# A decoder layer on one core: three of four delta sums on TensorE, and GpSimd's corrections spread through the first batch

**Profile.** One profiled execution on the slowest core, in us unless ns is written; L12 is line 12 of the kernel. 1 busy time (PEld: TensorE's weight loads), 2 busy tenths in 40 slices (PEclk: granted clock), 3 DMA queues, 4 the chain that ended last, 5 costly groups with the idle time before them and its releaser, 6 DMA issues.

```text
span 423.5 us, 5836 instructions
## 1 busy us (share of the span) xinstructions
PE 353.9 (84%) x1860; PEld 210.6 (50%) x1860; DVE 253.9 (60%) x442; ACT 209.4 (49%) x488; POOL 241.2 (57%) x226
## 2 busy tenths in 40 slices
PE   8797768977797787877869486999999999999972
PEld 3453345634465344643535242566666666666541
DVE  2979998898868896699789675121212222222124
ACT  4677866778876797848773100322322222212103
POOL 3079999999778978688789304133322333321214
PEclk9999596988989897996899798999999999999987
DMA  8040011161124301161008930111111111111062
GB/s 210 11 103 3 25 52 43 51 229 52 25 74 159 113 30 42 59 200 51 25 26 290 373 133 21 30 50 46 43 38 51 50 51 38 49 39 37 26 211 99
DMA packets 29455, 34.47 MB, mean 81 GB/s; under 512 B 4074, under 2 KB 23826, under 8 KB 29426
## 3 DMA queue, kind: packets, MB, share of 16 engines
q1 hardware_dynamic: 24770, 26.36, 19.6%
q0 software_dynamic: 2208, 6.03, 4.8%
q10 hardware_dynamic: 2448, 1.71, 1.5%
HBM read 28.92 MB, written 5.18 MB: 80 GB/s over the span
## 4 chain that ended last, share of the span: by engine, by line
PE 37%; DVE 5%; POOL 4%; ACT 4%; DMA 2%; issue 2%; DVEq 0%; POOLq 0%; ACTq 0%
PE psS L1632 19%; PE psD L1651 5%; PE psO L1651 4%; PE psD L1642 2%; PE psT L1392 1%; PE psT L1627 1%; PE psS L1473 1%; POOL experts L511 1%; DMA c_rows<-z_out 1%; ACT probT L731 1%; POOL rstd L500 1%; DVE u_sb L1144 1%; DMA delta<-x_rows,row_in 1%; PE psS L1689 1%; ACT experts L693 1%
## 5 line engine op out<-in xcount | busy, mean ns | idle before, releaser
L1632 PE MATMUL psS<-experts,delta 128*128 x184 | 86.5, 593 | 0.5 <-ACT delta L822 0.5
L511 POOL TENSOR_TENSOR experts<-experts,c_rows 128x1024 f32<-128x1024 f32 x31 | 73.3, 2364 | 21.2 <-DVE experts L988 20.6
L988 DVE TENSOR_TENSOR_SCAN experts<-experts,psD 128x512 f32<-128x512 f32 x64 | 74.3, 1202 | 0.1
L576 POOL DMA_INDIRECT z_out<-delta,row_out x23 | 22.7, 988 | 88.5 <-ACT delta L836 88.5
L1218 DVE COPY u_sb<-psD 128x512 f32<-128x512 f32 x23 | 15.9, 691 | 68.7 <-PE psD L1642 68.7
L693 ACT ACTIVATE experts<-delta,A_sb 128x255 f32<-128x255 f32 x128 | 54.7, 519 | 0.8 <-DVE du L933 0.8
L1392 PE MATMUL psT<-ident,probs_at 128*128 128x128 f32 x192 | 36.7, 323 | 19.4 <-ACT probT L731 19.4
L976 DVE TENSOR_TENSOR psD<-du,psD 128x512 f32<-128x512 f32 x64 | 41.5, 687 | 13.1 <-PE psD L1350 13.1
L1632 PEld LDWEIGHTS psS<-experts,delta 128*128 128x128 f32 x184 | 33.1, 190 | 24.3 <-issue 23.3
L1392 PEld LDWEIGHTS psT<-ident,probs_at 128*128 128x128 f32 x192 | 26.4, 166 | 30.1 <-ACT probT L731 28.3
L731 ACT COPY probT<-psT 128x512 f32<-128x512 f32 x48 | 28.1, 585 | 22.6 <-PE psT L1392 21.0
(11 more groups left out here) (241 smaller groups left out, 597.3 us busy)
## 6 DMA issues: line engine op xcount, KB each, us to landing
c_rows<-c_dram SPq DMA_DIRECT2D x32, 256.0 KB, 3.3
experts<-in_L_ffn_w_gate_dram SPq DMA_DIRECT2D x8, 512.0 KB, 5.9
experts<-in_L_ffn_w_up_dram SPq DMA_DIRECT2D x8, 512.0 KB, 6.9
experts<-in_L_ffn_w_down_dram SPq DMA_DIRECT2D x8, 512.0 KB, 7.9
x_in<-in_x_dram SPq DMA_DIRECT2D x4, 256.0 KB, 4.9
x_rows<-x_sb SPq DMA_DIRECT2D x4, 256.0 KB, 2.4
probs_at<-z_out SPq DMA_DIRECT2D x4, 256.0 KB, 5.0
c_rows<-z_out ACTq DMA_DIRECT2D x4, 256.0 KB, 6.2
```

The lines of the kernel that those rows point to most:

```text
L511: pool.tensor_tensor(states[:, g % ST], states[:, g % ST], c_rows[:, g % CR].rearrange("p n (o s) -> p n o s", o=1).broadcast_to([P, 2, HA ...
L988: dve.tensor_tensor_scan(states[:, g % ST, n].rearrange("p h s -> p (h s)"), dA[:, g % DA, n].rearrange("p h s -> p (h s)"), psD[:, n, :], ...
L1632: ins = pe.matmul(psS[:, bank, :], xgT[:, s % 2, k, :], gate_up_of(bass.ds(e, 1), i)[:, k, :], start=(k == 0), stop=(k == FC - 1))
```

**Starting point.**

- median of 3 runs: 423.34 us (422.63 to 424.5)
- the profiled execution's own time: 425.43 us
- its span: 423.5 us
- busy: TensorE matmul / VectorE / ScalarE / GpSimd: 84% / 60% / 49% / 57% of the span

**Computes.**

```python
delta = softplus(einsum('er,brl->bel', dt_proj_w, dt_lo) + dt_proj_b[None, :, None])
A = -exp(A_log)
def step(state, xs):                        # 256 steps, 16 states per channel
    d_t, B_t, C_t, u_t = xs
    state = state * exp(d_t[..., None] * A) + (d_t * u_t)[..., None] * B_t[:, None, :]
    return state, einsum('ben,bn->be', state, C_t)
```

**Modification.** Batches 1 to 3 get their delta from TensorE: two matmuls with the identity add the corrected part and the logarithm in a PSUM bank (psO for batch 1, psT for 2 and 3), and VectorE copies the sum out and multiplies it by u. GpSimd corrects batches 0 and 1 and splits the first half of B and C ahead of its first product; the corrections of batches 2 and 3 stand behind its steps 3 and 4 of batch 0, and the second split behind step 5. VectorE takes the sums in steps 1, 6 and 7. Some early work of TensorE and VectorE changes places, and nine filler matmuls go.

```diff
+        def delta_bank(b):
+            return psO[:] if b == 1 else psT[:]
 @@ SyncE
-                    if m == 6:
+                    if m == (6 if b else NP - 1):
                         if b == 0:
                             sp.wait_ge(du_rdy, B)
+                            sp.wait_ge(bc_rdy, TH)
 @@ GpSimd
-            for th in range(TH):
-                split_bc(th)
-            for b in range(B):
+            split_bc(0)
+            for b in range(BH):
                 fix_log(b)
...
                         multiply_c(NP * b + m)
                     if m == 1 and b > 0:
                         gate_output(b - 1)
+                    if b == 0 and BH <= m - 1 < B:
+                        fix_log(m - 1)
+                    if m == 5 and b == 0:
+                        pool.wait_ge(y_sum, sums(m + 1))
+                        split_bc(1)
 @@ VectorE
+            def take_sum(b):
+                dve.wait_ge(delta_sum, b)
+                bank = halves(delta_bank(b))
+                dve.tensor_copy(delta[:, b], bank)
+                dve.tensor_tensor(du[:, b], bank, u_sb[:, b], ALU.mult).then_inc(du_rdy, 1)
...
             take_bc(1)
-            take_wT(2)
             take_first_q()
             positive_part(1)
+            take_wT(2)
             take_wT(3)
...
-                    if 0 < g < B:
-                        finish_delta(g)
+                    if g == 1:
+                        take_sum(1)
+                    if g == 6:
+                        take_sum(2)
...
                         residual(b)
+                        if b == 0:
+                            take_sum(3)
 @@ TensorE
+            def sum_delta(b):
+                pe.wait_ge(fixed_rdy, b + 1)
+                pe.wait_ge(log_rdy, b // BH + 1)
+                if b == 1:
+                    pe.wait_ge(v_rdy, 1)
+                else:
+                    pe.wait_ge(psT_taken, taken[("prob", 3 * GROUPS - 1) if b == 2 else ("oT", 0)])
+                bank = halves(delta_bank(b))
+                pe.matmul(bank, ident[:], delta[:, b], start=True, stop=False)
+                pe.matmul(bank, ident[:], of_batch(e_log, b), start=False, stop=True).then_inc(delta_sum, 1)
...
             project_u(1)
+            project_dt(1)
             project_qk(0, 0, 1, psO, q_ps)
             transpose_w(2)
-            project_dt(1)
...
                     if g == 0:
-                        keep_warm(14, psT[:])
+                        keep_warm(5, psT[:])
+                        sum_delta(1)
...
                     elif m == 5:
+                        if b == 0:
+                            sum_delta(2)
...
                         project_out(b)
+                        if b == 0:
+                            sum_delta(3)
```

More of the change, by code:

```diff
@@ L305, in decoder_layer @@
                  "ctxT_ps ctxT_rdy ssmT_ps ssmT_rdy proj_ps tap_rdy conv_rdy u_rdy xdbl_ps half_rdy dt_rdy bc_hi_rdy bc_rest_rdy bc_rdy "
-                 "c_stored delta_ps abs_rdy relu_rdy exp_rdy log_rdy fixed_rdy du_rdy A_rdy D_rdy pick_rdy mask_rdy ones_rdy wT_ps wT_rdy wvo_rdy "
+                 "c_stored delta_ps delta_sum abs_rdy relu_rdy exp_rdy log_rdy fixed_rdy du_rdy A_rdy D_rdy pick_rdy mask_rdy ones_rdy wT_ps wT_rdy wvo_rdy "
                  "b_ps b_used dA_rdy scanned pair_rdy hC_rdy skip_rdy y_sum last_ps folded gated_rdy gatedT_ps "
@@ L314, in decoder_layer @@
          ctxT_ps, ctxT_rdy, ssmT_ps, ssmT_rdy, proj_ps, tap_rdy, conv_rdy, u_rdy, xdbl_ps, half_rdy, dt_rdy, bc_hi_rdy, bc_rest_rdy, bc_rdy,
-         c_stored, delta_ps, abs_rdy, relu_rdy, exp_rdy, log_rdy, fixed_rdy, du_rdy, A_rdy, D_rdy, pick_rdy, mask_rdy, ones_rdy, wT_ps, wT_rdy, wvo_rdy,
+         c_stored, delta_ps, delta_sum, abs_rdy, relu_rdy, exp_rdy, log_rdy, fixed_rdy, du_rdy, A_rdy, D_rdy, pick_rdy, mask_rdy, ones_rdy, wT_ps, wT_rdy, wvo_rdy,
          b_ps, b_used, dA_rdy, scanned, pair_rdy, hC_rdy, skip_rdy, y_sum, last_ps, folded, gated_rdy, gatedT_ps,
@@ L1390, in transpose_probs @@
                 take_turn(("prob", 3 * G + j))
+                if G == GROUPS:
+                    pe.wait_ge(du_rdy, 4)
                 for r in range(GH):
@@ L1398, in weigh_values @@
                     pe.wait_ge(norm_rdy, G)
-                if G > 0 and G % GROUPS == 0:
+                if G == 0:
+                    pe.wait_ge(du_rdy, 2)
+                elif G % GROUPS == 0:
                     pe.wait_ge(folded, G // GROUPS)
@@ L1425, in transpose_o @@
                 take_turn(("oT", b))
+                if b == 0:
+                    pe.wait_ge(du_rdy, 3)
                 for t in range(FC):
```

**Effect.** New time over old: 1.0131, so slower.

| | before | after |
|---|---|---|
| median | 422.86 us (10 runs, 420.36 to 425.25) | 428.79 us (10 runs, 425.67 to 429.78) |
| ratio | | 1.0131, 95% interval 1.010 to 1.0162 |
| span of the profiled execution | 423.5 us | 426.8 us |
| TensorE / VectorE / ScalarE / GpSimd busy | 84 / 60 / 49 / 57% | 82 / 59 / 49 / 56% |

The change makes the kernel 1.3% slower: the means differ by 5.5 us, the medians by 5.9. The traced execution of before was itself a late one (its launch took 425.43 us, the median is 422.86), so the spans differ by only 3.3 us. The traces are therefore used for where the time goes, the medians for how much.

The account below looks back on a forecast made before the run. VectorE and GpSimd were taken to meet at add_last in TensorE's list, GpSimd arriving late: 423.3 + 2 us of remaining delay = 425.3. It predicted 425.2 us, 8 times in 10 between 420.3 and 428.2.

Parts of the forecast that it names:

- VectorE has about 4 us less to do: First batches: copy and product replace batch 1's 4.15 us at about 1.4; with batches 2 and 3, some 4 us less.
- The reordered start: At the kernel's start, the changed order of early work takes about half a microsecond off VectorE's gain.
- GpSimd's corrections come back between steps 3 and 6: Batch 0: 11.4 us of GpSimd work returns; step 7's product ends 4 to 5 us later, add_last starts some 3 later.
- VectorE's lead is used up at add_last: Start of batch 1: VectorE's 4 us lead is spent waiting at add_last; about 2 us of delay remain.

**Why the prediction was right in its direction and wrong in its size.**

The forecast was 2 us slower, 425.2 us, with a range up to 428.2. The kernel got slower by 1.31% (1.0 to 1.6%), to 428.79 us.

**The main causes.** One is the early order of the change: TensorE's second delta projection goes ahead of q, and VectorE's copy of Wv's transposes goes behind q. With this order alone put back in the changed kernel it took 424.2 us, 1.0031 instead of 1.0131, and the first of batch 0's eight state-space steps began at 31.3 us instead of 36.6. The other is a ring of waits that the sums on TensorE bring in. The sum of batch 2 is ready in its PSUM bank in step 5, but VectorE takes it behind its scan of step 6; the transposes of the attention output need the same bank and wait 2.95 us; the next broadcasts of B stand behind them in TensorE's list, and VectorE waits for those. With the sums as the only change the kernel took 426.84 us, ratio 1.0056, and with this one take put a step earlier 422.7 us, ratio 0.999.

Step by step:

- *VectorE has about 4 us less to do, because a copy and a product out of PSUM take 1.4 us in place of 4.15.* The price was right: 1.36 us. That the saving carries to the end of the batch was the wrong step. Step 2 began 0.7 us early instead of 2.2 us late, so 2.9 us were won; then VectorE waited 3.06 us for the attention scores, for it was no longer the last to arrive. And from step 5 to step 8 it lost 5.3 us: 1.8 because the matmuls of a sum stand ahead of the broadcasts for step 6, 2.3 in the ring, 1.2 for the take of the last sum. The forecast counted the operations of the sums on VectorE, but not those on TensorE, nor the waits written into the diff: that a sum must be taken before its bank is used again, and where in VectorE's list the taking stands.
- *The reordered start costs half a microsecond.* This term was too small. The first step began 2.2 us late between the two traces (at granted clocks of 0.87 and 0.72), and 3.4 us late between two runs with GpSimd's new order at the same clock of 1.00 (34.7 with the new order, 31.3 with the old). The forecast saw VectorE's copy move, and not that TensorE's transposes of the next weight wait for that copy; in the trace that began at 34.7 they waited 1.13 us for it. With GpSimd's old order the late start is at least in part hidden, because VectorE has to wait for GpSimd's first correction anyway (0.99 us in the kernel before); the changed kernel with all of GpSimd's early work back in front began its first step at 33.7, no later than the kernel before. With GpSimd's second split of B and C out of the way that correction comes earlier, and the order decides. Alone in the kernel before, the order measured 1.0017 (0.9983 to 1.0051), which can't be told from nothing.
- *GpSimd's corrections come back between steps 3 and 6, its step 7 product ends near 91.5, and add_last (TensorE's sum of step 7, at the start of batch 1) starts 3 us late.* The mechanism was right and too small: the product ended at 94.6 and add_last started 6.1 us late, as GpSimd's whole list had been shifted by the late first scan and by a late scan of step 3. But it was not what the changed kernel waits for: add_last stood only 0.79 us for GpSimd, and with all corrections back in front the kernel took 427.64 us, 1.0125. It is the path behind the last one. With the sums taken back from TensorE instead, add_last waited 4.30 us for GpSimd and the kernel took 429.4 us, 1.0148.
- *VectorE's lead is used up at add_last.* It had no lead by then: at step 8 it was 5.3 us behind.

So the forecast named a late path that was really there, and missed a second one of the same length as well as most of the start. That the direction came out right is in part luck, as the path it named is not the one that the changed kernel waits for.

The two paths hide each other. With the early order in place, the sums alone cost 1.1% (1.0125 against 1.0017 for the order alone), GpSimd's moved work (with VectorE's own sums in the later steps) 1.3% (1.0148), and both together no more than that (1.0131). What stays open is how the 1.3% divides exactly, as the interval of each part reaches 0.3 to 0.6% to either side. Open too is all that the early order costs: with the sums on TensorE and GpSimd's list as before the change, the new order measured 1.0125 and the old one 1.0056, though in the traces the first step began no later with the new one (33.7 against 34.6). GpSimd's moved work with nothing else changed was not run, nor the earlier take in the changed kernel; with GpSimd's path beside it, nothing shows that it would help there.

**What to carry to other kernels.**

Moving a result into a PSUM bank that others share adds a wait to the bank's next user; look in the taker's list for the last place that is free of cost, which is where it waits anyway. When taking back one part of a slower change gives nothing, look whether a second path ends at almost the same time, and try each part alone on the old kernel. A copy that looks free to move on one engine may be what the next work of another engine waits for.

**What was not expected of the hardware.**

VectorE's product of delta and u, two SBUF tensors, took 2.73 us before the change beside GpSimd's product of two SBUF tensors, and 0.68 after it with one operand in PSUM. Beside a GpSimd operation on one tensor (L480, from 32.50) the same product of two SBUF tensors had taken 0.69. After the change another of VectorE's operations on two SBUF tensors, the gating of batch 0, took 2.80 us beside GpSimd's product from 101.28, where it had taken 0.68 before:

```profile
96.08 0.68 DVE L1033 SCALAR_TENSOR_TENSOR gx<-gx,x 128x512 f32<-128x512 f32 x1
```

```profile
101.39 2.80 DVE L1047 SCALAR_TENSOR_TENSOR gx<-gx,x 128x512 f32<-128x512 f32 x1
```

The Trainium skill, "GPSIMD Engine Reference", section Specifications, says that GpSimd's SBUF interfaces are shared with VectorE and contended when a VectorE instruction has two SBUF inputs; the 2.73 and 2.80 us agree. It can fall on the other engine: beside the gating that took 0.68, GpSimd's addition from 96.19 took 1.70 us instead of 1.27.

TensorE's granted clock in the first 32 us was not the same from run to run: 0.72 from 20 to 32 us after the change, 1.00 in the run with the same early order and the sums back on VectorE, though the instructions were the same until then. That moved the first step by about 2 us (36.6 against 34.7), so the starts of two single traces are compared only at like clocks. And a wait can be paid twice. In the run with the early order and the sums back on VectorE the clock fell between 87 and 88 us, while TensorE stood 2.37 us for VectorE, and was still 0.50 of full speed (1.2 GHz) behind its 4.30 us for GpSimd: the four matmuls of add_last took 3.78 us instead of 1.98. It is not so each time: behind the wait of 2.95 us the changed kernel's clock stayed at 1.00, and before the change the four took 3.32 us at a clock near 0.5 without such a wait.
